# One z product per token tile ahead of the convolution units, and transposes by TensorE in place of transposing DMAs

## The chip, the cores and the metric

One Trainium2 chip, 8 cores. Each core computes one sequence of the batch of 8, with its own copy of the program and the weights; no data passes between cores. The metric is the device time of the slowest core in microseconds; lower is better.

## What is computed

For each sequence x of 2048 tokens and 1024 features: a layer norm, then a state-space mixer and a mixture of 8 experts (top 2) on the same normalised tokens, and both are added to x.

```python
xn = _layernorm(x)
x = x + mixer(xn) + experts(xn)

# mixer
z, xBC, dt = split(xn @ in_proj_w)          # 2048, 2048 + 128 + 128, 32 columns
xBC = silu(causal_conv4(xBC, conv_w) + conv_b)
x_part, B, C = split(xBC)                   # 32 heads of 64, state 128
dt = softplus(dt + dt_bias)
state = state * exp(-exp(A_log) * dt) + (x_t * dt_t) outer B_t
y_t = state . C_t
y = (y + x_part * D) * silu(z)
out = (y * rsqrt(mean(y ** 2) + EPS) * norm_w) @ out_proj_w

# experts
logits = xn @ gate_w.T
w, sel = top_k(logits, 2); w = softmax(w)
out = sum over the two of w * (xn @ expert_w[sel].T)
```

## The kernel before

Each engine runs an order written out by hand (`prog_tensor`, `prog_scalar`, `prog_vector`, `prog_gpsimd`, `prog_sync`); semaphores tie them. The SP queue and the GpSimd (POOL) queue issue the DMAs in the order of their programs.

**Head.** 16 token tiles of 128 tokens are loaded (XR), VectorE takes the statistics, GpSimd the reciprocal root, and the tile is normalised into XNT by ScalarE (`normalise`, L1063) or, for tiles 8, 10, 12 and 14, by GpSimd (L679). TensorE turns each tile into XN (`xn_transpose`, L773), which ScalarE or VectorE evacuates, and makes the 40 columns of steps and gates (`dt_gate`, L786). All tiles are also stored to xnd, from where the expert stage gathers them.

**Projection.** Convolution unit n (`x_proj`, 36 of them, L805) is 16 matmuls: 128 channels by 1024 tokens. ScalarE copies it (XB) and starts the sum (ACC, L1090), VectorE adds the three other taps (`x_conv`, L1238), ScalarE takes the silu (`x_silu`) and it is stored, channels first, to sxd (the first two channel tiles, B and C, stay in SBUF as BFM and CFM). `unit(n)` takes first the first halves of 8 channel tiles, then the second. A z product (`z_proj`, 64 of them, L826) is 8 matmuls, 128 tokens by 512 columns; ScalarE takes the silu and it is stored to szd. `z_after(n)` says how many are done after unit n: one per unit up to unit 7, two per unit from unit 8 on. PA has two halves for units (unit n waits for `acc0` of n-2), PZ two banks for z products. VectorE also computes, behind the convolutions of units 7, 8, 11 to 16 and 18, the steps, the top two, the ranks and the one-hot tiles with which tokens are sorted by expert. GpSimd loads projection weights (WT, 8 buffers, cast from fp32), z weights (WZ) and the expert weights (WE, 64 loads, two per unit), each behind a unit's `xh_mm`.

**Expert stage.** 39 slots of 128 tokens, each of one expert. GpSimd gathers a slot's tokens into XST (3 buffers; buffer 2 lies where the last x rows are staged, so slot 2 waits for their store), TensorE turns them with 8 bf16 transposes (`slot_transpose`, L914), ScalarE evacuates to XTT (L1176), TensorE makes 16 matmuls (`slot_expert`, L934), VectorE scales (L1454), and the result is stored. The 8 transposes of slot s+1 stand ahead of the matmuls of slot s. Between them ScalarE casts the output weights.

**Scan.** 16 chunks of 128 tokens: state update (`p_half`), outputs (`y_half`), gating on VectorE, 16 transposes of the gated rows (`y_transpose`, L1012) and the output product of the chunk before (`out_proj`, L1031, 32 matmuls). The x rows of a chunk come from sxd by a transposing DMA of the SP queue into SX (`chunk_x`, L542), and B's transposed form BTM by one such DMA (L577) when everything is stored. PTB is the PSUM room of all transposes, two halves of 1024 bf16 columns.

## Time and profile before

| | us |
|---|---|
| median of 3 runs | 653.54 (650.47 to 655.76) |
| span of the profiled execution, slowest core | 650.7 |
| spans of the 8 cores in it | 643.1 to 650.7 |
| TensorE busy | 600.2 |
| VectorE busy | 419.3 |
| ScalarE busy | 336.4 |
| GpSimd busy | 192.7 |

Busy time is the time in which an engine shows at least one instruction; register, semaphore and DMA-issuing instructions are not counted. Matmuls are pipelined: the pitch from one group's start to the next is what it costs, the duration of a single one is longer. A wait for several semaphores is put down to the one that came last.

### The profile page before, as it was taken

The page shows a single profiled execution, that of the slowest core. Times are in us where ns is not written, and L with a number is a line of the kernel's source. Part 1 is how long each engine was busy: PE and PEld are TensorE (multiplying, and loading weights), DVE is VectorE, ACT ScalarE, POOL GpSimd, SP SyncE. Part 2 cuts the span into 40 slices and gives each one's busy share as a digit, 9 for nine tenths or more (in the row PEclk, how much of TensorE's full clock was granted, in tenths as well). Part 3 has the DMA queues.
Part 4 walks back from the last instruction along what each step waited for, and adds up shares of the span by engine and source line. Part 5 has one row for each costly group of instructions (what it writes and reads, how often), then busy time and mean ns, then how long its engine had stood idle before and what let it go on. Part 6 is the DMA issues. An engine that isn't in the chain of part 4 may idle for free.

```text
span 650.7 us, 11239 instructions; the slowest of 8 cores (643.1 to 650.7 us)
## 1 busy us (share of the span) xinstructions
PE 600.2 (92%) x3374; PEld 293.9 (45%) x3374; DVE 419.3 (64%) x454; ACT 336.4 (52%) x420; POOL 192.7 (30%) x244
## 2 busy tenths in 40 slices
PE   1856989999999999997999999999699999999997
PEld 0523534445444444443555555554244444444443
DVE  4449777599965645643333333335789898998984
ACT  3745769665466566564455522221454445454452
POOL 3569613111122210032222222220424334243330
PEclk9978989999999999999999999999799999999999
DMA  8998599999999998457998747552899999999973
GB/s 234 248 232 255 114 181 178 189 185 192 182 214 169 172 181 194 129 133 165 265 301 249 251 141 156 172 127 100 228 184 193 252 219 232 209 238 264 190 211 123
DMA packets 88488, 127.74 MB, mean 196 GB/s; under 512 B 41776, under 2 KB 50224, under 8 KB 87920
## 3 DMA queue, kind: packets, MB, share of 16 engines
q1 hardware_dynamic: 69200, 82.63, 46.9%
q0 software_dynamic: 19232, 44.39, 40.9%
q8 instruction: 32, 0.52, 0.3%
q14 instruction: 24, 0.20, 0.1%
HBM read 104.27 MB, written 39.58 MB: 221 GB/s over the span
## 4 chain that ended last, share of the span: by engine, by line
PE 68%; DVE 12%; DMA 6%; DVEq 5%; issue 4%; ACT 3%; SPq 1%; another core or an unknown queue 0%; ACTq 0%; POOLq 0%
PE PA L934 20%; PE PZ L1031 13%; PE PA L805 12%; PE PZ L826 12%; DVE ACC L1238 6%; DMA XR<-x 5%; PE PT L914 3%; PE PA L999 2%; PE PA L974 2%; PE PA L969 2%; PE PA L993 2%; PE PT L1012 1%; DVE S L1482 1%; DVEq L1519 1%; ACT ACC L1090 1%
## 5 line engine op out<-in xcount | busy, mean ns | idle before, releaser
L1238 DVE SCALAR_TENSOR_TENSOR ACC<-XB,CF,ACC 128x1024 f32<-128x1024 bf16 x108 | 139.2, 1290 | 66.7 <-ACT ACC L1090 61.2
L934 PE MATMUL PA<-WE,XTT 128*128 x624 | 141.1, 379 | 1.8 <-ACT XTT L1176 1.6
L805 PE MATMUL PA<-XN,WT 128*128 128x512 bf16 x576 | 135.0, 388 | 1.1 <-ACT XN L1069 0.6
L826 PE MATMUL PZ<-WZ,XN 128*128 128x512 bf16 x512 | 119.4, 386 | 0.4 <-ACT ZST L1107 0.3
L1454 DVE TENSOR_SCALAR YST<-PA,WSL 128x1024 bf16<-128x1024 f32 x39 | 50.1, 1284 | 104.1 <-PE PA L934 91.2
L1031 PE MATMUL PZ<-WOUT,GTT 128*128 128x512 bf16 x512 | 113.1, 379 | 1.0 <-ACT GTT L1199 0.9
L934 PEld LDWEIGHTS PA<-WE,XTT 128*128 128x128 bf16 x624 | 59.6, 98 | 66.8 <-issue 2.6
L805 PEld LDWEIGHTS PA<-XN,WT 128*128 128x128 bf16 x576 | 57.0, 100 | 70.7 <-issue 7.8
L1176 ACT COPY XTT<-PT 128x1024 bf16<-128x1024 bf16 x39 | 39.5, 1012 | 84.0 <-PE PT L914 84.0
L826 PEld LDWEIGHTS PZ<-WZ,XN 128*128 128x128 bf16 x512 | 50.1, 99 | 61.4 <-issue 4.1
L1031 PEld LDWEIGHTS PZ<-WOUT,GTT 128*128 128x128 bf16 x512 | 50.0, 98 | 61.6 <-issue 1.9
L653 POOL DMA_INDIRECT XST<-xnd,IDX x39 | 38.1, 978 | 125.2 <-PE PT L914 91.8
L1192 ACT CAST YB<-PA 128x1024 bf16<-128x1024 f32 x32 | 32.4, 1012 | 53.9 <-PE PA L999 53.9
L623 POOL DMA_DIRECT2D WE<-we x64 | 34.3, 542 | 84.8 <-PE PA L805 84.1
L1204 ACT ACTIVATE SQJ<-GG 128x2048 bf16<-128x2048 bf16 x16 | 30.6, 1912 | 42.4 <-DVE GG L1503 42.4
L1090 ACT ACTIVATE ACC<-PA,CF 128x1024 f32<-128x1024 f32 x36 | 43.8, 1215 | 0.0
L1100 ACT ACTIVATE SXF<-ACC 128x1024 bf16<-128x1024 f32 x32 | 34.0, 1061 | 13.5 <-DVE ACC L1238 13.3
L1482 DVE TENSOR_TENSOR S<-PA,WST 128x1024 bf16<-128x1024 f32 x30 | 36.6, 1220 | 4.7 <-PE PA L974 3.6
L1087 ACT CAST XB<-PA 128x1024 bf16<-128x1024 f32 x36 | 36.4, 1012 | 0.0
L1107 ACT ACTIVATE ZST<-PZ 128x512 bf16<-128x512 f32 x64 | 35.3, 599 | 0.5 <-DMA szd<-ZST 0.5
L1199 ACT COPY GTT<-PT 128x1024 bf16<-128x1024 bf16 x32 | 32.5, 1018 | 1.2 <-PE PT L1012 1.2
L773 PE MATMUL PT<-CB,XNT 128*128 128x128 bf16 x128 | 12.3, 253 | 21.8 <-ACT XNT L1063 13.6
(145 smaller groups left out, 614.2 us busy)
## 6 DMA issues: line engine op xcount, KB each, us to landing
WE<-we POOLq DMA_DIRECT2D x64, 256.0 KB, 9.4
ysd<-YST SPq DMA_DIRECT2D x39, 256.0 KB
XR<-x SPq DMA_DIRECT2D x16, 512.0 KB, 17.7
szd<-ZST SPq DMA_DIRECT2D x64, 128.0 KB, 8.4
sxd<-SXF SPq DMA_DIRECT2D x32, 256.0 KB, 7.1
WOS<-wo SPq DMA_DIRECT2D x16, 512.0 KB
SZ<-szd SPq DMA_DIRECT2D x16, 512.0 KB
XC<-x SPq DMA_DIRECT2D x16, 512.0 KB, 9.1
```

The costliest lines, as they stand in the source:

```text
L653: e.indirect_dma_start(out=XST[s % 3][:], out_offset=None, in_=xnd, in_offset=bass.IndirectOffsetOnAxis(ap=IDX[:, s:s + 1], axis=0)).then_ ...
L805: li = e.matmul(PA[:, (n % 2) * 1024 + j * 512: (n % 2) * 1024 + (j + 1) * 512], WT[b][:, k * 128:(k + 1) * 128], XN[:, k * L + half * D + ...
L826: li = e.matmul(PZ[:, b * 512:(b + 1) * 512], XN[:, k * L + c * 128:k * L + (c + 1) * 128], WZ[blk % 2][:, k * 512:(k + 1) * 512], start=( ...
L934: li = e.matmul(PA[:, (s % 2) * 1024 + j * 512: (s % 2) * 1024 + (j + 1) * 512], XTT[s % 2][:, k * 128:(k + 1) * 128], WE[k][:, bass.ds(fi ...
L1031: li = e.matmul(PZ[:, j * 512:(j + 1) * 512], GTT[c % 2][:, k * 128:(k + 1) * 128], WOUT[:, k * D + j * 512: k * D + (j + 1) * 512], start ...
L1087: e.copy(XB[b][:, 4:1028], ps).then_inc(xb_ev, 1)
L1090: e.activation(ACC[b][:], ps, AF.Identity, scale=CF[:, C_CW + ft * 4:C_CW + ft * 4 + 1], bias=CF[:, C_CB + ft:C_CB + ft + 1]).then_inc(acc ...
L1107: e.activation(ZST[u % 4][:], PZ[:, z_bank(u) * 512:(z_bank(u) + 1) * 512], AF.Silu).then_inc(z_ev, 1)
L1176: e.copy(XTT[s % 2][:], tpb(("slot", s), True)).then_inc(st_ev, 1)
L1238: li = e.scalar_tensor_tensor(ACC[b][:], XB[b][:, 4 - t:1028 - t], CF[:, C_CW + ft * 4 + t:C_CW + ft * 4 + t + 1], ACC[b][:], ALU.mult, AL ...
L1454: e.tensor_scalar(YST[s % 2][:], PA[:, (s % 2) * 1024:(s % 2 + 1) * 1024], WSL[:, s:s + 1], None, ALU.mult).then_inc(e_ev, 1)
L1482: e.tensor_tensor(v3(S[(c + 1) % 2][:, sl], 32), v3(PA[:, 0:1024], 32), mid(WST[:, c * NH:(c + 1) * NH], 32, NH), ALU.mult).then_inc(s_new, 1)
```

## The change

- `unit(n)` is now n // 2, n % 2: both halves of a channel tile follow each other, so 4 weight buffers (WT) do instead of 8.
- Head: all 16 tiles are loaded one after the other and normalised by ScalarE; VectorE evacuates all of them. TensorE makes z product c (first weight block) behind the gates of tile c, before any convolution unit. These 16 are stored by GpSimd. The steps and gates go to a room in PA instead of PZ.
- Projection: 42 z products are spread over the 36 units, 6 stand behind them. The expert loads start with unit 0 and are ordered anew.
- Expert stage: a slot's tokens are read as fp32 words of two bf16 features, so 4 fp32 transposes (with an fp32 identity that is loaded over a mask of the constants) take the place of 8. They stand between the first matmuls of the slot before, behind k = 0, 1, 2 and 3. XTT is then read with a stride of two elements, and the expert weights' rows are permuted on the host to match.
- The transposing DMAs are gone. B is turned by TensorE in two steps ahead of slots 17 and 20. x rows are loaded untransposed, 256 tokens at a time (`pair_x`, XF), and turned by TensorE: chunks 0 and 1 ahead of slots 25, 27, 29 and 31, chunk 2 at the start of the scan, chunk c+3 in the middle of `out_proj(c)`. ScalarE evacuates them to SX (two buffers).
- `skip_x(0)` moves from behind slot 35 to behind the last slot; DTX, XD, YST get other rooms.

```diff
+BT_AFTER = [17, 20]
+XT_AFTER = [25, 27, 29, 31]
+NZL = 6
+NWT = 4
 def unit(n):
-    if n < 16:
-        return n % 8, n // 8
-    return 8 + (n - 16) // 2, (n - 16) % 2
+    return n // 2, n % 2
 def z_after(n):
-    return 6 + 2 * (n - 7) if n >= 8 else max(n - 1, 0)
+    return NCH + (NZU - NZL - NCH) * (n + 1) // NXU
...
+            def pair_x(p):
+                b, nth = xf_of(p)
+                if p == 0:
+                    all_stored()
+                    e.wait_ge(wo_cast, 16)
+                if p == 2:
+                    e.wait_ge(e_mm, NSLOT)
+                if p == 1:
+                    e.wait_ge(x_tr, 4)
+                if p >= 4:
+                    e.wait_ge(x_tr, 4 * p - 8)
+                e.dma_start(
+                    out=v3(XF[b][:], 16),
+                    in_=sxd.rearrange("(a q) t -> q a t", q=128)[
+                        :, :, p * 256:(p + 1) * 256]
+                ).then_inc(xf_ld[b], 16)
...
-            all_stored()
-            e.dma_start_transpose(out=v3(BTM[:], NCH), in_=BFM[:]
-                                  ).then_inc(btm_ld, 16)
...
+            e.dma_start(out=WDG[:], in_=d["wdg"]).then_inc(wdg_ld, 16)
+            z_weights(0)
+            for c in range(NCH):
+                if c >= 5:
+                    store_z(c - 5)
                 rstd_of(c)
                 shift_of(c)
+                if c == 8:
+                    proj_weights(0)
+                if c == 12:
+                    z_weights(1)
+                if c == 14:
+                    proj_weights(1)
...
-            for c in range(8):
+            for c in range(4):
                 xn_transpose(c)
                 if c >= 1:
                     dt_gate(c - 1)
-                if c == 4 or c == 5:
-                    x_proj(c - 4, [0])
+            for c in range(NCH):
+                if c >= 3:
+                    dt_gate(c)
+                z_proj(c)
+                if c == 2:
+                    xn_transpose(4)
+                if 3 <= c < NCH - 2:
+                    xn_transpose(c + 2)
...
+            def x_transpose(c, h):
+                b, nth = xf_of(c // 2)
+                e.wait_ge(xf_ld[b], 16 * nth)
...
+                for j in range(8):
+                    o_ = (h * 8 + j) * 256 + c % 2 * 128
+                    li = e.transpose(dst[:, j * 128:(j + 1) * 128],
+                                     XF[b][:, o_:o_ + 128], ident)
+                li.then_inc(x_tr, 1)
+            def slot_transpose(s, b):
+                if b == 0:
+                    e.wait_ge(xs_ld[s % 3], 16 * (s // 3 + 1))
+                    tp_wait(e, ("slot", s))
+                dst = tpb(("slot", s))
+                li = e.transpose(dst[:, b * 128:(b + 1) * 128],
+                                 XSTP[s % 3][:, b * 128:(b + 1) * 128],
+                                 ident32)
...
+                xt = XTT[s % 2][:].rearrange("p (b t i) -> p b i t", b=4, i=2)
                 for k in range(NK):
                     for j in range(2):
...
-                            XTT[s % 2][:, k * 128:(k + 1) * 128],
+                            xt[:, k // 2, k % 2, :],
...
+                    if k < 4 and s + 1 < NSLOT:
+                        slot_transpose(s + 1, k)
...
+                    if k == 8 and j == 0 and c + 3 < NCH:
+                        x_transpose(c + 3, 0)
+                        x_transpose(c + 3, 1)
...
-            normalise(0)
-            for c in range(8):
-                if c < 7:
-                    normalise(c + 1)
-                xn_out(c)
+            for c in range(NCH):
+                normalise(c)
+                if c >= 3:
+                    z_out(c - 3)
+            dt_out(0)
+            for u in range(NCH - 3, NCH):
+                z_out(u)
+            dt_out(1)
```

## Rows read from the trace of the kernel before

**Rows 1.** Windows of core 4: us, busy by engine, PEclk, DMA share, GB/s.

```profile
0.00:94.00 94.00, 61.35 (x434) 32.63 (x435) 58.48 (x80) 56.55 (x77) 51.98 (x74) 0.91 0.89 211
94.00:290.00 196.00, 195.65 (x949) 90.58 (x948) 134.20 (x170) 122.97 (x184) 37.59 (x67) 1.00 0.93 179
300.10:455.40 155.30, 152.72 (x937) 78.69 (x938) 54.57 (x45) 56.09 (x55) 35.19 (x37) 1.00 0.70 194
469.90:640.20 170.30, 165.51 (x938) 81.38 (x937) 153.57 (x144) 87.15 (x90) 61.43 (x59) 1.00 1.06 219
```

**Rows 2.** Waits of TensorE before 97 us: total, times, longest.

```profile
PE PT L773 <- ACT XNT L1063: 13.6, 3, 10.0
PE PT L773 <- POOL XNT L679: 8.2, 2, 6.1
```

**Rows 3.** The chain that ended last: start us, us, what.

```profile
10.22 32.20 DMA XR<-x
...
121.52 0.86 PE PT L836 x2
```

**Rows 4.** Timeline of TensorE: start us, us, engine, line, what [idle before].

```profile
90.09 0.36 PE L786 MATMUL PZ<-WDG,XN 128*128 128x40 bf16 x8 [2.83 <-ACT XN L1069]
90.32 3.38 PE L826 MATMUL PZ<-WZ,XN 128*128 128x512 bf16 x8
...
97.18 3.62 PE L826 MATMUL PZ<-WZ,XN 128*128 128x512 bf16 x16
100.64 3.62 PE L805 MATMUL PA<-XN,WT 128*128 128x512 bf16 x16
...
290.35 3.62 PE L826 MATMUL PZ<-WZ,XN 128*128 128x512 bf16 x16
```

**Rows 5.** Timeline, tile 9: VectorE's statistics, ScalarE's normalisation.

```profile
31.59 0.69 DVE L1225 BATCH_NORM_STATS2 BST<-XR 128x6 f32<-128x512 f32 x1 [1.94 <-DMA XR<-x]
...
34.86 1.24 ACT L1063 ACTIVATE XNT<-XR,NB,RSTD 128x1024 bf16<-128x1024 f32 x1 [4.25 <-POOL NB L641]
```

**Rows 6.** Landing times of z weight loads (L619), then projection weight loads (L613).

```profile
DMA to landing us min/median/max: 11.3/12.1/16.0
...
DMA to landing us min/median/max: 5.6/9.5/21.0
```

**Rows 7.** Timeline of TensorE at the start of the expert stage.

```profile
300.12 3.70 PE L934 MATMUL PA<-WE,XTT 128*128 x16 [1.56 <-ACT XTT L1176]
306.14 0.61 PE L914 MATMUL PT<-CB,XST 128*128 128x128 bf16 x8 [2.31 <-DMA XST<-xnd,IDX]
```

**Rows 8.** Timeline of VectorE, then its convolutions grouped over 94 to 180 us.

```profile
93.06 0.17 DVE L1269 TENSOR_SCALAR ANEG<-ANEG 128x32 f32<-128x32 f32 x1
...
174.01 7.92 DVE L1238 SCALAR_TENSOR_TENSOR ACC<-XB,CF,ACC 128x1024 f32<-128x1024 bf16 x6
...
182.80 4.00 DVE L1238 SCALAR_TENSOR_TENSOR ACC<-XB,CF,ACC 128x1024 f32<-128x1024 bf16 x3
...
L1238 DVE SCALAR_TENSOR_TENSOR ACC<-XB,CF,ACC 128x1024 f32<-128x1024 bf16 x32 | 41.0, 1284 | 10.6 <-ACT ACC L1090 8.9
```

**Rows 9.** Timeline of TensorE in a slot of the expert stage.

```profile
346.38 0.61 PE L914 MATMUL PT<-CB,XST 128*128 128x128 bf16 x8
346.82 1.46 PE L934 MATMUL PA<-WE,XTT 128*128 x6
```

**Rows 10.** Line L836, the fp32 segment product: its weight loads, ns min/median/max.

```profile
L836 PEld LDWEIGHTS PT<-DTA,CF x2: 190/190/190, 121.1 to 121.4; 128*128 128x128 f32 x2
```

**Rows 11.** Page, costliest groups: weight loads of the expert matmuls.

```profile
L934 PEld LDWEIGHTS PA<-WE,XTT 128*128 128x128 bf16 x624 | 59.6, 98 | 66.8 <-issue 2.6
```

**Rows 12.** The chain in the scan.

```profile
469.99 6.91 PE PZ L1031 x32
...
489.88 0.89 PE PT L1012 x16
...
631.38 7.07 PE PZ L1031 x32
```

More of the change, by code:

```diff
@@ L136, in build_nc @@
         cb_ld = sem("cb_ld")
+        id32_ld = sem("id32_ld")
         wdg_ld = sem("wdg_ld")
-        wt_ld = [sem("wt_ld%d" % i) for i in range(8)]
+        wt_ld = [sem("wt_ld%d" % i) for i in range(NWT)]
         wz_ld = [sem("wz_ld%d" % i) for i in range(2)]
@@ L158, in build_nc @@
         sx_st = [sem("sx_st%d" % i) for i in range(4)]
-        btm_ld = sem("btm_ld")
+        bt_tr = sem("bt_tr")
+        bt_ev = sem("bt_ev")
         z_mm = sem("z_mm")
         z_ev = sem("z_ev")
+        z0_st = [sem("z0_st%d" % i) for i in range(4)]
         z_st = [sem("z_st%d" % i) for i in range(4)]
@@ L192, in build_nc @@
         wo_cast = sem("wo_cast")
-        sx_ld = [sem("sx_ld%d" % i) for i in range(3)]
+        xf_ld = [sem("xf_ld%d" % i) for i in range(3)]
+        x_tr = sem("x_tr")
+        sx_ev = sem("sx_ev")
         sz_ld = [sem("sz_ld%d" % i) for i in range(3)]
@@ L293, in build_nc @@
               for i in range(NCH)]
-        WT = [at("WT%d" % i, NK * 128, BF16, room(i, 4)) for i in range(8)]
+        WT = [at("WT%d" % i, NK * 128, BF16, room(i, 4)) for i in range(NWT)]
         XNT = [at("XNT%d" % i, D, BF16, room(i % 8, 6 + i // 8))
@@ L352, in build_nc @@
         ACC = [at("ACC%d" % i, D, F32, p + i * 4096) for i in range(2)]
-        YST = [at("YST%d" % i, D, BF16, p + i * 4096) for i in range(2)]
+        YST = [at("YST%d" % i, D, BF16, p + i * 2048) for i in range(2)]
+        DTXO = p + 4096
         p += 8192
@@ L396, in build_nc @@
         ident = CB[:, B_ID:B_ID + 128]
+        ident32 = CF[:, C_MSEG:C_MSEG + 128]
+        XSTP = [t[:].bitcast(F32) for t in XST]
         def v3(ap, a):
@@ L501, in prog_sync @@
                         ).then_inc(id_ld, 16)
-            for c in range(1, 8):
+            for c in range(1, NCH):
                 tokens(c)
@@ L506, in prog_sync @@
                         ).then_inc(cb_ld, 16)
-            for c in range(8, NCH):
-                tokens(c)
-            for c in range(10):
+            for c in range(NCH):
                 store_tokens(c)
             for n in range(NXU + 1):
-                if n < 6:
-                    store_tokens(10 + n)
                 if n >= 1 and n - 1 in sx_no:
@@ new lines, in prog_gpsimd @@
+                if c == 12:
+                    z_weights(1)
+                if c == 14:
+                    proj_weights(1)
+            for u in range(NCH - 5, NCH):
+                if u == NCH - 3:
+                    proj_weights(2)
+                    proj_weights(3)
+                store_z(u)
+            e.wait_ge(xn_act, NCH)
+            for n in range(NXU + 1):
+                if n >= 1:
+                    e.wait_ge(xh_mm, n)
+                if n % 2 == 0 and NWT <= n // 2 + 3 < 18:
+                    proj_weights(n // 2 + 3)
+                if n == 3:
@@ L795, in x_proj @@
                 e.wait_ge(wt_ld[b], 16 * nth)
+                if n == 1:
+                    e.wait_ge(dl_ev, 2)
                 if n >= 2:
                     e.wait_ge(acc0, n - 1)
-                if half == 0:
-                    e.wait_ge(xn_ev, 4 * (parts[-1] + 1))
-                else:
-                    e.wait_ge(xn_ev, 12)
-                    e.wait_ge(xn_evd, 4)
                 for k in range(NK):
-                    for j in parts:
+                    for j in range(2):
                         li = e.matmul(
@@ L875, in slot_ids @@
                 li.then_inc(ids_mm, 1)
-            for c in range(8):
+            for c in range(4):
                 xn_transpose(c)
@@ L946, in slot_expert @@
                 li.then_inc(e_mm, 1)
-            slot_transpose(0)
+            e.wait_ge(id32_ld, 16)
+            for b in range(4):
+                slot_transpose(0, b)
             for u in range(z_after(NXU - 1), NZU):
@@ L1409, in ids_out @@
                                 ).then_inc(ids_ev, 1)
-            for c in range(12):
-                stats(c)
+            for c in range(NCH + 2):
+                if c < NCH:
+                    stats(c)
+                if c >= 2:
+                    xn_out(c - 2)
             e.wait_ge(cf_ld, 16)
@@ L1442, in products_out @@
                         e.wait_ge(sx_st[i], 16 * 8)
-                    for i in range(4):
-                        e.wait_ge(z_st[i], 16 * 16)
+                    for u in range(NZU - 4, NZU):
+                        z_stored(e, u)
                 e.tensor_tensor(v3(GT[:, q4 * 512:(q4 + 1) * 512], 4),
@@ L1643, in make_inputs @@
                                 .reshape(16, 128, D)),
[L1644 removed]
+        we=np.ascontiguousarray(we.reshape(NE, 4, 128, 2, D)
+                                .transpose(0, 2, 1, 3, 4)
                                 .reshape(NE, 128, NK * D)),
```

291 lines of the change are left out of this document (131 added, 160 removed).

## The prediction, made before the result was known

> **What bounds the kernel now.** I read the stretches by stage first [rows 1], then who TensorE waits for before 97 us [rows 2], then the chain and the timelines inside each stage. To be seen: TensorE is busy 61 of the first 94 us, at a clock of 0.91, then almost without a gap: 195.65 of 196 us to the end of the projection, 152.7 of 155.3 in the expert stage, 165.5 of 170.3 in the scan [rows 1]. So behind the head TensorE's own instructions set the time, and each one added or removed counts in full unless it lands in one of the few gaps. In the head it waits for normalised tokens, 13.6 and 8.2 us [rows 2], and those wait for the x tiles: the chain stands on their load until 42.4 us, which is tile 11 [rows 3].
>
> **The profiled execution** has a span of 650.7 us. I work against that and carry the difference over to the median of the runs, 653.5 us (2.8 us more).
>
> **Head.** Now, at 97.2 us, TensorE has done 9 conv units (0 to 8) and 6 z products [rows 4]. Afterwards each token tile is followed by one z product, and conv unit 0 starts when z product 15 is done. Call that moment H. It comes from two sides. By the tiles: tile 11 is there at 42.4 us; four more are 2.1 MB at the 211 GB/s of [rows 1], 10 us, less a little because two weight tiles ride along instead of six: about 51 us. From the start of a tile's statistics to the end of its normalisation it took 31.59 to 36.10 us, 4.5 us [rows 5]; then transposes 0.45, evacuation 0.7 and two gates with two z products, 2 x 2.0: 51 + 4.5 + 5.2 = 60.7 us. By TensorE: the first z weights are issued at about 2 us rather than 25; such a load took 11.3 to 16.0 us [rows 6], so 18 us. A tile is a z product 1.73, transposes 0.45, a gate 0.23 [rows 4], 2.43 us with its seams; 16 of them are 39 us, plus some 3 us because the engine starts at half clock (the z product at 90.3 us took 3.38 us; 16 matmuls at full clock 3.46 [rows 4]): 60 us. I take **H = 61**. Bounds: 57 (weights at 14 us) and 96 (18 + 16 x 4.86, at half clock throughout). GpSimd now stores z(c-5) ahead of tile c's statistics, so a late z product would hold back later tiles; with TensorE less than three tiles behind none is late. VectorE takes over all XN evacuations (0.7 us each) and idles enough in the head. The ring of 4 projection weights instead of 8 is filled 6 units (33 us) ahead, against 21.0 us at worst for such a load [rows 6]: hidden; if not, unit n waits.
>
> **Projection (H to the first expert matmul, now at 300.12 us [rows 7]).** From 97.18 to 290.35 us [rows 4] lie 27 units of 3.45 and 54 z products of 1.73, 186.5 us; the rest of the 193.2, 6.7 us, is segment, rank and id products, which stay. TensorE's work after H: 36 x 3.45 + 48 x 1.73 + 6.7 + slot transposes 0.3 = 214.1, so 275 us if nothing waits.
> But something will. Today a unit has two z products beside it, 6.9 us, and VectorE needs 3.96 (six conv instructions, two units, took 7.92 us [rows 8]). Afterwards it has 42/36 = 1.17 z products, 5.5 us. Units 7 to 18 also carry VectorE's work for steps, ranks and routing: from 93.06 to 182.80 us lie 11 convolutions (43.5 us) and 10.6 us of idle, so that work is 89.7 - 43.5 - 10.6 = 35.6 us [rows 8]. Over twelve units VectorE needs 12 x 3.96 + 35.6 = 83.1 us. TensorE needs 12 x 6.9 + 6.7 = 89.5 today and so covers it; afterwards 12 x 3.45 + 14 x 1.73 + 6.7 = 72.3. TensorE can be two units ahead at most (two halves of PA, two z banks), so **some 11 us of new waiting** appear at units 11 to 20. Bounds: 5 (the run-ahead takes two units' slack) and 16 (the table loads of the exponentials come on top, when VectorE has no air). After unit 35 two z products come as now, but six more instead of two; z product 60 waits for the evacuation behind silu 35: +2. First expert matmul: 275 + 11 + 2 = **288 us, 12 us earlier**. The 2.31 us for slot 2's gather [rows 7] go with the expert stage, since the gather gets 10 us more.
>
> **Expert stage, now 155.3 us [rows 1].** A slot is 16 matmuls, 3.46, and 8 bf16 transposes, 0.44 (346.38 to 346.82) [rows 9]. The eight go, four fp32 ones come, each between matmuls. The trace has no fp32 transpose. From below: like a bf16 one of the same 128 columns, 0.056. From above: an ordinary fp32 product of 512 columns, two instructions, took 0.86 [rows 3]; a quarter is 0.215. A transpose only moves data (the bf16 ones write bf16 into PSUM), so I take it near the first, 0.07 with a little for the load between. The load of an fp32 stationary tile shows 190 ns [rows 10] against 98 ns for a bf16 one [rows 11]; both fit behind the 216 ns matmul ahead. Sum: 39 x 3.45 + 39 x 4 x 0.07 + B and x transposes (48 x 0.056) = 134.6 + 10.9 + 2.7 = 148.2, **-7 us**; with the bounds 146.0 and 170.8.
> Beside this stands a rule. The rows give 0.056 to 0.215 and no more. The Trainium skill, *TensorE: Matmul & The Clock Gate*, section Terms, says that transpose mode on trn2 is four times faster for FP32; by it the stage is 145.7, by the ordinary product 170.8.
> ScalarE's evacuation (1.0 us) now starts after k = 3, with 1.7 us of matmuls left: hidden; if not, each slot waits.
>
> **Scan, now 170.3 us from the first output product to the last [rows 1].** 14 chunks of x are turned by TensorE, 16 transposes each, 0.89 us [rows 12]: 12.5 us. Chunk 2's lie in a gap at the start (-0.6). From the first output product (469.99) to the fifteenth (631.38) it took 161.4 us; pure work is 14 x (6.91 + 0.89 + 3.45) = 157.5 [rows 12]. The 3.9 us between are VectorE's (busy 153.6 of 170.3 [rows 1]); a period of 12.1 instead of 11.25 us gives it air, so I take back 3. ScalarE gets two evacuations more per chunk (2.0 us); it is busy 87 of 170 [rows 1]. The x loads run a pair ahead, and the transposing loads leave the sync queue: nothing on the path. Chunk 0's skip product moves behind the last slot: 0.4. Sum **+9.3 us** (bounds 8 and 13).
>
> **Sum.** -12 - 7 + 9.3 = -9.7: 641 us in the profile's terms, **643.8 us** as the median.
>
> **Rivals.**
> 1. *Slower: an fp32 transpose costs like an fp32 product.* Place: between the matmuls of each slot. With t for one, the whole sum is -20.7 + 156 t; it turns at t = 0.133 us. At 0.215 it is +12.8: 666 us. For: the only fp32 products in the trace [rows 3]. Against: they multiply. Chance 0.14.
> 2. *The loads don't hide.* The matmul behind a transpose has only 56 ns for its own weight load, now read with a stride of two elements. With 98 ns more [rows 11], t = 0.154: +3.3, 657 us. Chance 0.12. The Trainium skill, same page, section Weight-path perf modes, has the fast weight load off for FP32 and on for strided 2-byte columns: by that only the load behind the 216 ns matmul gets longer, and the 190 ns agree in direction.
> 3. *The head stays slow.* If waits keep TensorE at half clock, as at 90.3 us [rows 4], H is 70 (a third of the tiles) to 96: 653 to 679 us. For: the clock is 0.91 over the head [rows 1]. Against: z products now fill the gaps. Chance 0.12.
> 4. *The expert weights are late*: the same 64 loads in a stage 12 us shorter, with the DMA engines already 0.93 busy [rows 1]. The projection's gain is gone: 656 us. Chance 0.04.
>
> **How the numbers follow.** The forecast holds 0.58, with its own range 632 to 651 (H 57 to 64, waiting 5 to 16, t 0.056 to 0.1, scan 8 to 13, not all at one end). About 1% (6.5 us) is what a measurement of this kernel tells from no change, so faster means under 647. Faster: 0.55 of the forecast. Within 1%: 0.03 of the forecast, 0.10 of rival 2, 0.05 of rival 3, 0.02 of rival 4: 0.20. Slower: 0.14 + 0.02 + 0.07 + 0.02 = 0.25. The range takes the forecast, rival 2 and the lower part of rival 3: 632 to 662, leaving out rival 1 and the worst heads.
>
> **What would show it.** Head: conv unit 0 starts near 61 us with 16 z products before it, most at full clock. Projection: VectorE without idle time over units 7 to 18, TensorE waiting some 11 us behind ScalarE; none, or 20 us, makes that term wrong. First expert matmul near 288. Expert stage: a slot is 3.45 + 4t; 3.7 us is the forecast, 4.1 rival 2, 4.3 rival 1. Scan: a period near 12.1 us without VectorE waits. A head at half clock or a slot over 4.0 us would make the prediction wrong.

## The result, and the profile after

| | before | after |
|---|---|---|
| median us | 654.54 (4 runs) | 679.75 (4 runs, 677.51 to 694.75) |
| profiled execution, slowest core | 650.7 | 678.2 |
| its cores | 643.1 to 650.7 | 673.3 to 678.2 |

The change makes the kernel slower: ratio 1.039 [1.034, 1.044], where 643.8 us and a gain were forecast. In the execution that took 694.75 us the cores of one die ran at a lower clock, and it is not in the ratio. The profiled execution after is read on core 3, its slowest.

Windows by stage, the same view as [rows 1]: head, projection, expert stage, scan.

```profile
0.00:71.00 71.00, 44.90 (x384) 25.60 (x385) 34.64 (x65) 29.32 (x35) 30.60 (x76) 0.95 0.95 251
71.00:285.00 214.00, 203.56 (x966) 92.95 (x965) 163.50 (x195) 142.48 (x213) 45.50 (x83) 0.98 0.94 171
301.70:476.10 174.40, 166.25 (x840) 85.66 (x839) 54.64 (x46) 59.86 (x59) 33.08 (x35) 0.99 0.61 173
490.90:668.00 177.10, 175.83 (x1146) 93.01 (x1145) 154.34 (x144) 111.03 (x116) 56.31 (x62) 1.00 0.71 204
```

The difference of the two spans is 27.5 us. Taken from the moments of the first expert matmul, the last one and the last output product, it lies so:

| us | before, core 4 | after, core 3 | difference | forecast |
|---|---|---|---|---|
| conv unit 0 behind 16 z products | - | 71.0 | | 61 |
| first expert matmul | 300.1 | 301.7 | +1.6 | -12 |
| first to last expert matmul | 155.0 | 174.4 | +19.4 | -7 |
| from there to the last output product | 191.7 | 198.4 | +6.7 | +9.3 |

The cores differ, and core 4 of before reaches its first expert matmul last of all. In the means over the eight cores the three differences are +3.8, +17.7 and +8.5 us. Nearly all of the loss is in the expert stage; beside it, the gain of the projection did not come. Four readings of the profile after say where to look.

**Head.** Timeline of TensorE, core 3:

```profile
25.83 6.89 PE L826 MATMUL PZ<-WZ,XN 128*128 128x512 bf16 x24
...
51.08 1.24 PE L826 MATMUL PZ<-WZ,XN 128*128 128x512 bf16 x5 [0.95 <-ACT ZST L1144]
...
65.05 3.57 PE L826 MATMUL PZ<-WZ,XN 128*128 128x512 bf16 x8 [3.90 <-ACT ZST L1144]
68.41 0.47 PE L794 MATMUL PA<-WDG,XN 128*128 128x40 bf16 x8
68.72 2.49 PE L826 MATMUL PZ<-WZ,XN 128*128 128x512 bf16 x8
71.04 3.62 PE L810 MATMUL PA<-XN,WT 128*128 128x512 bf16 x16
```

Waits of core 3 before 75 us (total, times, longest):

```profile
POOL szd L681 <- ACT ZST L1144: 16.1, 5, 5.7
...
ACT ZST L1144 <- DMA szd<-ZST: 5.9, 2, 4.2
PE PZ L826 <- ACT ZST L1144: 4.8, 2, 3.9
```

All x tiles are there at 40.5 us, earlier than the 51 assumed, and the first z weights at 18.9, about as assumed (18). But the first z product starts at 25.83, as four tiles are turned ahead of it. Then z products wait for their bank, the bank for ScalarE, and ScalarE for a staging buffer whose store has not landed. The store behind the long stall was issued at 51.49 and took 12.7 us; the second megabyte of z weights, issued at 49.98, was under way until 63.9. GpSimd's stores issued from 48 to 60 us:

```profile
DMA to landing us min/median/max: 7.5/11.0/12.7
```

Behind such a stall a z product takes 3.57 us instead of 1.89: half clock, 1.2 instead of 2.4 GHz.

**Projection.** Waits of core 3 from 75 to 301 us:

```profile
ACT SXF L1137 <- DVE ACC L1288: 27.1, 10, 5.2
...
PE PZ L826 <- ACT ZST L1144: 6.1, 3, 3.2
PE PT L871 <- DVE HOTV L1442: 6.0, 4, 2.4
```

These 12.1 us are the new waiting. 10.4 of them stand where some 11 were forecast, behind VectorE, directly or by way of ScalarE, which itself waits for VectorE's sums (first line). The other 1.7 us stand ahead of z product 60, where 2 were forecast.

**Expert stage.** The chain through one slot of core 3, then ScalarE's timeline in the same slot:

```profile
360.79 0.11 PE PT L944
360.90 1.73 PE PA L966 x8
362.63 0.12 issue
362.75 0.68 PE PA L966 x2
363.44 0.16 PE PT L944
```

```profile
361.05 1.01 ACT L1209 COPY XTT<-PT 128x1024 bf16<-128x1024 bf16 x1 [2.29 <-PE PT L944]
```

A slot takes 4.3 us: 3.45 of matmuls, four fp32 transposes at a pitch of 0.11 (360.09 to 360.20 between the starts of transpose and next matmul), and a seam, time lost where two slots meet: 0.12 of issue, a first pair that takes 0.68 instead of 0.43, and 0.05 more at the first transpose. The raw records of TensorE's sequencer (the part that reads its instructions and waits for semaphores) in this seam: it is done with the slot before at 360.79 and has the semaphore of the evacuation at 362.10. Then come a register load from 362.20 (299 ns), two address instructions from 362.56 on, the first weight load at 362.72, three more address instructions and the second weight load at 363.03. The last matmul of the slot before started at 362.25, so the next could have started at 362.47. Before, a slot took 3.90 (3.46 + 0.44 of [rows 9]).

Ahead of the transposes of slot 37 (counted from 0) comes one long wait. TensorE's timeline, then SyncE's and GpSimd's issues, then the chain:

```profile
458.92 0.68 PE L966 MATMUL PA<-WE,XTT 128*128 x2 [0.18 <-issue]
463.12 0.44 PE L944 MATMUL PT<-CF,XST 128*128 128x128 f32 x1 [3.52 <-DMA XST<-xnd,IDX]
```

```profile
447.65 0.38 SPq L559 DMA_DIRECT2D XF<-sxd  x1
...
449.11 0.94 POOL L670 DMA_INDIRECT XST<-xnd,IDX  x1 [3.43 <-PE PT L944]
```

```profile
449.11 13.77 DMA XST<-xnd,IDX
```

The gather issued at 449.11 meets the 1 MB load of x rows (`pair_x(1)`), issued at 447.65, which takes 15.8 us to land. It takes 13.8 us itself; those issued at 427 and 432 took 3.3 to 3.4.

**Scan.** The chain, one chunk:

```profile
515.34 3.45 PE PZ L1072 x16
518.79 0.89 PE PT L934 x16
519.68 3.45 PE PZ L1072 x16
...
524.86 0.89 PE PT L1050 x16
...
527.48 0.65 PE PZ L1072 x3
```

A period is 12.14 us, as forecast (12.1), without a wait.

### The profile page after: what moved, and what is told of

Its sections match the earlier page's. It is cut to its first block, busy times and chain, and to the rows that moved or that the text cites. A ratio compares the mean times of both kernels' runs of the same rounds, so it can differ in the third digit from the quotient of the medians.

```text
span 678.2 us, 11593 instructions; the slowest of 8 cores (673.3 to 678.2 us)
## 1 busy us (share of the span) xinstructions
PE 623.1 (92%) x3490; PEld 312.3 (46%) x3490; DVE 428.4 (63%) x468; ACT 359.8 (53%) x444; POOL 169.9 (25%) x261
## 4 chain that ended last, share of the span: by engine, by line
PE 75%; DMA 8%; DVE 8%; issue 3%; DVEq 3%; ACT 2%; POOL 1%; SPq 0%; ACTq 0%; POOLq 0%
PE PA L966 20%; PE PZ L1072 16%; PE PA L810 13%; PE PZ L826 11%; DVE ACC L1288 4%; DMA szd<-ZST 3%; PE PT L944 3%; DMA XR<-x 2%; DMA XST<-xnd,IDX 2%; PE PT L934 2%; PE PA L1038 2%; PE PA L1032 2%; PE PA L1013 2%; PE PT L1050 2%; PE PA L1008 2%
## 5 line engine op out<-in xcount | busy, mean ns | idle before, releaser
L966 PE MATMUL PA<-WE,XTT 128*128 x624 | 163.8, 381 | 4.6 <-issue 2.4
L826 PE MATMUL PZ<-WZ,XN 128*128 128x512 bf16 x512 | 124.6, 391 | 11.1 <-ACT ZST L1144 11.0
L810 PE MATMUL PA<-XN,WT 128*128 128x512 bf16 x576 | 131.8, 382 | 0.0
L1072 PE MATMUL PZ<-WOUT,GTT 128*128 128x512 bf16 x512 | 115.2, 379 | 0.9 <-ACT GTT L1246 0.9
L966 PEld LDWEIGHTS PA<-WE,XTT 128*128 128x128 bf16 x624 | 61.1, 98 | 65.6 <-issue 25.3
L1144 ACT ACTIVATE ZST<-PZ 128x512 bf16<-128x512 f32 x64 | 37.2, 593 | 20.8 <-PE PZ L826 15.0
L1220 ACT COPY SX<-PT 128x1024 bf16<-128x1024 bf16 x32 | 31.0, 1016 | 30.1 <-PE PT L934 30.1
L944 PE MATMUL PT<-CF,XST 128*128 128x128 f32 x156 | 43.4, 281 | 3.5 <-DMA XST<-xnd,IDX 3.5
```

The source lines that it names most:

```text
L810: li = e.matmul(PA[:, (n % 2) * 1024 + j * 512: (n % 2) * 1024 + (j + 1) * 512], WT[b][:, k * 128:(k + 1) * 128], XN[:, k * L + half * D + ...
L826: li = e.matmul(PZ[:, b * 512:(b + 1) * 512], XN[:, k * L + c * 128:k * L + (c + 1) * 128], WZ[blk % 2][:, k * 512:(k + 1) * 512], start=( ...
L944: li = e.transpose(dst[:, b * 128:(b + 1) * 128], XSTP[s % 3][:, b * 128:(b + 1) * 128], ident32)
L966: li = e.matmul(PA[:, (s % 2) * 1024 + j * 512: (s % 2) * 1024 + (j + 1) * 512], xt[:, k // 2, k % 2, :], WE[k][:, bass.ds(first + j * 512 ...
L1072: li = e.matmul(PZ[:, j * 512:(j + 1) * 512], GTT[c % 2][:, k * 128:(k + 1) * 128], WOUT[:, k * D + j * 512: k * D + (j + 1) * 512], start ...
L1144: e.activation(ZST[u % 4][:], PZ[:, u % 2 * 512:(u % 2 + 1) * 512], AF.Silu).then_inc(z_ev, 1)
```

## The experiments

Moments are given over the eight cores of a run. U0 is conv unit 0's start, E the first expert matmul, X the time from there to the last one, S from the last one to the last output product.

| kernel | U0 | E | X | S | median us | ratio to before |
|---|---|---|---|---|---|---|
| changed kernel | 68.5 to 71.8 | 299 to 302 | 170.3 to 175.7 | 198.4 to 199.2 | 679.75 | 1.039 [1.034, 1.044] |
| s_bf16_batch | 68.9 to 71.8 | 300 to 303 | 158.8 to 165.0 | 197.5 to 199.7 | 669.54 | 1.025 [1.021, 1.029] |
| s_fp32_batch | 66.9 to 72.5 | 298 to 304 | 154.3 to 162.3 | 197.5 to 199.2 | 667.88 | 1.023 [1.018, 1.029] |
| s_bf16_woven | 69.7 to 71.8 | 300 to 303 | 169.2 to 175.6 | 197.5 to 199.2 | 681.15 | 1.044 [1.038, 1.049] |
| s_fp32_early | 69.1 to 72.0 | 300 to 303 | 156.0 to 165.1 | 197.5 to 199.2 | 668.65 | 1.024 [1.019, 1.030] |
| s_fp32_hoist | 68.5 to 72.0 | 298 to 303 | 158.7 to 165.4 | 197.5 to 199.2 | 672.34 | 1.030 [1.025, 1.035] |
| x_pair1_36 | 67.0 to 72.1 | 297 to 304 | 168.9 to 169.8 | 197.5 to 199.2 | 676.73 | 1.034 [1.023, 1.045] |
| p_spread | 66.1 to 71.9 | 285 to 292 | 169.1 to 175.3 | 197.5 to 199.2 | 671.75 | 1.026 [1.016, 1.036] |
| h_zw1_early | 69.7 to 71.6 | 299 to 303 | 169.6 to 175.6 | 197.9 to 199.2 | 681.80 | 1.042 [1.031, 1.052] |
| h_act_store | 66.0 to 71.3 | 295 to 304 | 168.8 to 176.3 | 197.5 to 199.3 | 679.95 | 1.042 [1.036, 1.049] |
| h_act_start | 63.2 to 67.4 | 293 to 297 | 169.2 to 177.1 | 197.7 to 200.0 | 678.87 | 1.041 [1.034, 1.047] |
| h_tok_late | 56.8 to 62.3 | 292 to 299 | 168.9 to 174.7 | 197.5 to 199.2 | 675.45 | 1.035 [1.029, 1.041] |
| b_head_proj | 69.3 to 71.6 | 300 to 303 | 152.2 to 156.6 | 187.3 to 193.7 | 654.79 | 1.003 [1.000, 1.005] |
| b_all | 66.8 to 70.5 | 288 to 291 | 154.8 to 157.1 | 197.6 to 199.2 | 651.61 | 0.999 [0.996, 1.001] |
| b_all2 | 56.8 to 61.7 | 288 to 294 | 154.7 to 156.1 | 197.5 to 199.3 | 653.69 | 1.002 [1.000, 1.005] |
| b_best | 57.4 to 61.5 | 286 to 293 | 152.9 to 154.7 | 188.6 to 193.0 | 643.44 | 0.986 [0.982, 0.990] |
| b_no_late | 64.6 to 67.5 | 285 to 290 | 152.7 to 160.2 | 187.4 to 191.1 | 640.95 | 0.982 [0.977, 0.987] |
| b_act_all | 63.7 to 66.4 | 285 to 288 | 153.0 to 154.6 | 186.8 to 194.1 | 640.27 | 0.981 [0.976, 0.986] |

### The slot: word size or place

**s_bf16_batch** and **s_bf16_woven**: bf16 transposes, as before, in a batch ahead of a slot's matmuls, and woven in pairs.

```diff
-                li = e.transpose(dst[:, b * 128:(b + 1) * 128],
-                                 XSTP[s % 3][:, b * 128:(b + 1) * 128],
-                                 ident32)
+                for q in (2 * b, 2 * b + 1):
+                    li = e.transpose(dst[:, q * 128:(q + 1) * 128],
+                                     XST[s % 3][:, q * 128:(q + 1) * 128],
+                                     ident)
```

```diff
 # s_bf16_batch and s_fp32_batch only
             for s in range(NSLOT):
+                if s + 1 < NSLOT:
+                    for b in range(4):
+                        slot_transpose(s + 1, b)
...
-                    if k < 4 and s + 1 < NSLOT:
-                        slot_transpose(s + 1, k)
```

> The changed kernel with the slot part undone: 8 bf16 transposes of slot s+1 in one batch ahead of the matmuls of slot s, no stride in XTT; everything else as changed. In the changed kernel a slot takes 4.35 us: 3.45 for matmuls, 4 x 0.11 for fp32 transposes and 0.46 of idle time where two slots meet. Both theories (the place of the transposes, the fp32 words) expect about 3.90 us per slot, an expert stage of 158 us (155.3 + 2.7 for the B and x transposes) instead of 174.6, and 661 to 664 us in all instead of 679.8. If the time stays over 670, the slot part is not what costs.

> The changed kernel with 8 bf16 transposes again, but in the places of the fp32 ones, two behind each of k = 0 to 3; no stride in XTT. Theory of the place: 3.45 + 0.45 + some 0.45 idle where slots meet = 4.3 to 4.35 us per slot, 679 us. Theory of the fp32 words: 3.9 us per slot, 662 us.

With the word size undone and the woven place kept, the stage stays as long as in the changed kernel; with the place undone too it is 12 us shorter (means 173.2 and 161.0). **s_fp32_batch** is the fourth corner, fp32 words in the batch's place:

> The changed kernel with one thing moved: the four fp32 transposes of the next slot's tokens stand in a batch ahead of the 16 matmuls of a slot, instead of one behind each of its first four pairs. Against s_bf16_batch (eight bf16 transposes in the same place: expert stage 158.8 to 165.0 us) this prices the word size alone. Theory (both take the same time, as a 128x128 fp32 transpose takes 0.11 us and a bf16 one 0.056, so 4 x 0.11 = 8 x 0.056): expert stage 158 to 165 us, as there, time 666 to 671. Rival 1 (fp32 words as in the forecast, at 0.07 each, save 0.17 us a slot): expert stage 6 us shorter, 153 to 159. Rival 2 (fp32 costs more where it stands in a row, as by weight loads of 0.14 to 0.19 us that nothing covers): 0.2 us a slot more, 166 to 173.

Its slot takes 3.89 us where that of s_bf16_batch takes 3.90, and its stage is as long or a little shorter (means over the cores 159.4 and 161.0). So the place costs the slot its time, and four fp32 transposes cost what eight bf16 ones cost.

**s_fp32_early** puts a transpose behind each of the first four of the 16 matmuls, so the evacuation starts four matmuls earlier; **s_fp32_hoist** leaves them and only moves the register load ahead of the wait.

```diff
 # s_fp32_early
-                    if k < 4 and s + 1 < NSLOT:
-                        slot_transpose(s + 1, k)
+                        if k < 2 and s + 1 < NSLOT:
+                            slot_transpose(s + 1, 2 * k + j)
 # s_fp32_hoist
-                e.wait_ge(st_ev, s + 1)
                 reg = e.alloc_register("slot%d" % s)
                 e.reg_load(reg, ESI[0:1, s:s + 1])
+                e.wait_ge(st_ev, s + 1)
```

> The changed kernel with its four fp32 transposes behind the first four matmuls of a slot (k = 0 and 1) instead of behind k = 0 to 3: the evacuation gets two more pairs of matmuls (0.86 us) as cover. Theory of the place (the evacuation of XTT and then the register load of the next slot's expert come too late): the idle time where slots meet goes, 3.45 + 0.44 = 3.89 us per slot, 662 us in all. Theory of the fp32 words (their loads and the stride of two cost it): still 4.35 us, 680 us.

> The changed kernel with the register load of a slot's expert moved ahead of the wait for XTT's evacuation. Register load and first address arithmetic stood 0.6 us behind that wait in the trace. Theory of the place: the idle time shrinks by the 0.3 us of the load, 4.05 us per slot, 668 us. Theory of the fp32 words: no change, 680 us.

The first edit takes the whole seam away, the second all but 0.09 us: a slot of s_fp32_hoist is 3.98 us. The chain of s_fp32_early on core 4 (L904 are the G products, outside the slot's own work), then the seam of s_fp32_hoist on the same core:

```profile
351.34 2.59 PE PA L966 x12
353.93 0.22 PE PT L904 x4
354.15 0.22 PE PA L966
354.37 0.11 PE PT L944
354.48 0.21 PE PA L966
```

```profile
358.57 0.01 issue
358.59 0.38 PE PA L966
358.96 0.16 PE PT L944
```

In s_fp32_early there is no "issue" any more, and a slot is 3.89 us, as before (3.90). The two mechanisms are one seam seen from its two ends. In the changed kernel evacuation, semaphore, register load and addresses need 1.85 us in a row, from the end of the last transpose (360.90) to the first matmul of the next slot (362.75), and the second matmul waits for addresses once more; the matmuls behind the last transpose gave 1.73.

The stage is only 12.6 and 11.0 us shorter in the mean in these two runs, not 39 times 0.42. Slots with other products in them lose less (4.5 against 4.3 us where x is turned), and the long wait for a gather is still there, 0.8 us longer than in the changed kernel.

**x_pair1_36** issues the second x load behind slot 36 instead of 33 (`if s == 36: pair_x(1)`).

> The changed kernel with the second load of x rows (1 MB in pieces of 512 bytes) issued ahead of slot 36 instead of slot 33, behind most gathers. In the changed kernel a gather issued behind it takes 10 us and more, TensorE waits up to 3.5 us in slot 37 and runs its next matmuls at half clock. Theory that this load delays the gathers: the wait for a gather goes, 3 to 5 us less in the expert stage. Rival: the load is only needed later and comes too late for chunk 2, so that the start of the scan takes what the slots give; or the gathers are slow by themselves: no gain.

All cores now have 168.9 to 169.8 us where they had 170.3 to 175.7: the load did hold up the gathers, by 1 to 6 us, most on the cores that set the end. No core waits for a gather any more, and S is as before. With the seam gone too (b_all, below, which otherwise differs only ahead of this stage) the mean is 155.9 instead of 169.3, so the seam is worth 13.4 us.

### The projection

**p_spread** gives units 7 to 18 more z products and leaves three for the end instead of six.

```diff
-NZL = 6
+NZL = 3
-    return NCH + (NZU - NZL - NCH) * (n + 1) // NXU
+    return NCH + (n + 1) + sum(1 for i in (7, 8, 11, 12, 13, 14, 15, 16, 17)
+                               if i <= n)
```

> The changed kernel with the z products spread otherwise: two instead of one behind the units 7, 8 and 11 to 17, where VectorE has its extra work, 45 instead of 42 in all, and 3 instead of 6 behind the last unit. Theory of VectorE's excess: the waiting of units 8 to 19 (from 112 to 197 us TensorE is idle for some 10 us and at half clock for 3.4 us) shrinks to 3 or 4 us, the first expert matmul comes 6 to 9 us earlier, near 294 us. Rival (fixed waits for tables and one-hot tiles): no gain, since the excess moves to other units.

TensorE's waits from 75 to 292 us on core 3:

```profile
PE PZ L827 <- ACT ZST L1145: 3.4, 1, 3.4
...
PE PT L872 <- DVE HOTV L1443: 1.0, 1, 1.0
```

4.4 us remain of 12.1, and the first expert matmul comes about 10 us earlier with the same TensorE work and the same U0. The waiting was there for the reason that the forecast gave, and the clock comes back with it: over 112 to 200 us on core 3 it is 1.00 instead of 0.96.

### The head

**h_zw1_early** issues the second megabyte of z weights behind tile 6 instead of 12 (`if c == 6: z_weights(1)`). **h_act_store** has ScalarE issue the first 16 z stores, right behind each evacuation, instead of GpSimd:

```diff
 # in prog_scalar, z_out(u)
                              ).then_inc(z_ev, 1)
+                if u < NCH:
+                    e.wait_ge(z_ev, u + 1)
+                    e.dma_start(out=szd[u, :, 0:512], in_=ZST[u % 4][:]
+                                ).then_inc(z0_st[u % 4], 16)
```

> The changed kernel with the second z weight load issued at tile 6 instead of tile 12 (33 us instead of 50 us). In the changed kernel TensorE waits 4.8 us in z products 9 and 14 for ScalarE, which waits for stores of z rows that GpSimd issued behind 1 MB of weights, and restarts at half clock: convolution unit 0 starts at 71 us. Theory of the stores behind the weights: these waits go, unit 0 starts at 64 to 66 us, and the time falls by 4 to 6 us. Rival (the tiles bound the head): the earlier weights delay the last x tiles and unit 0 starts at 71 us or later, no gain.

> One part of the head moved, all else as in the changed kernel: ScalarE issues the store of each of the first 16 z products itself, right behind the evacuation that it stores, on a DMA queue of its own, instead of GpSimd, whose queue holds the second megabyte of z weights ahead of the stores. Theory (the head is late by stores that queue behind weights): ScalarE's waits for szd in the head (5.9 us) go, TensorE's waits on ZST before 75 us (4.8 us) and the half clock behind them go, conv unit 0 starts at 64 to 67 us instead of 71, and the whole is 3 to 6 us shorter than the changed kernel, 672 to 676. Rival (the stores are slow because the load of the weights holds the DMA engines, not because of their place in a queue): unit 0 stays at 69 to 71 and the time at 677 to 680.

Neither helps: the stall moves with the weights (in h_zw1_early it is one wait of 5.8 us at 50.9), and a queue of its own leaves the stores as slow. Waits of h_act_store, core 3, before 75 us, then its DMA issues on core 1 (KB each, median us to landing):

```profile
ACT ZST L1134 <- DMA szd<-ZST: 9.2, 3, 4.4
```

```profile
xnd<-XNT SPq DMA_DIRECT2D x16, 256.0 KB, 15.3
...
szd<-ZST ACTq DMA_DIRECT2D x16, 128.0 KB, 8.6
```

The stores take no less time (8.6 us against 7.7 in the changed kernel), with the 16 DMA engines 0.95 busy over the head there. The Trainium skill, *DMA: Bandwidth & Descriptors*, section Issuing engines are not separate DMA queues, says that transfers started by different engines run on the same 16 DMA engines and interleave; this run agrees.

**h_act_start** adds to it that z product c follows as soon as tile c is turned; **h_tok_late** adds to that the 16 token stores (4 MB) behind conv units 0 to 7.

```diff
 # h_act_start
-            for c in range(4):
-                xn_transpose(c)
-                if c >= 1:
-                    dt_gate(c - 1)
+            xn_transpose(0)
+            xn_transpose(1)
             for c in range(NCH):
-                if c >= 3:
-                    dt_gate(c)
+                dt_gate(c)
                 z_proj(c)
-                if c == 2:
-                    xn_transpose(4)
-                if 3 <= c < NCH - 2:
+                if c < NCH - 2:
                     xn_transpose(c + 2)
 # h_tok_late, in the loop over conv units
+                if n < 8:
+                    store_tokens(2 * n)
+                    store_tokens(2 * n + 1)
```

> The run before this one (ScalarE issues the first 16 z stores), and z product c is started as soon as token tile c is turned instead of behind four tiles: the order of TensorE is T0, T1, then gate c, z product c, transposes of tile c+2. Theory (the four-tile run-up wastes TensorE time from about 12 to 26 us): the first z product starts at 14 to 17 us instead of 25.8, but the next ones wait for tiles that land at about 2 us each, until the last at 40.5; what is gained is what the last z products are ahead, 2 to 5 us more: unit 0 at 60 to 64 us, the whole 668 to 673. Rival (the last token tile at 40.5 us and the products behind it set the end of the head, and the clock does not rise for a TensorE that waits between tiles): unit 0 within 1 us of the run before.

> h_act_start (ScalarE issues the first 16 z stores, z products start as soon as their tile is turned), and the 16 stores of normalised tokens (4 MB), which stood on SyncE's queue in the head, are issued two by two behind conv units 0 to 7. Theory (the head is bound by bytes: 18.5 MB before 75 us with the DMA engines over 90% busy, so that every store and load takes 8 to 20 us to land): waits for szd stores fall from 11.0 to under 4 us, unit 0 starts at 58 to 62 us instead of 63 to 67, the whole 665 to 674. Rival (TensorE's clock and the arrival of the 16 token tiles set it, and the token stores lie in the shadow of these): unit 0 at 63 to 67 still, the time within 2 us of h_act_start's 678.9.

The early start is worth some 4 us at U0 and at E against h_act_store (means 65.2 for 69.2 and 295.7 for 299.9). It hardly shows in the median, as the slowest core of that run had the longest expert stage (177.1 us, 4.3 of them a wait for a gather as above). Without the token stores U0 comes at 57 to 62 us, 5 us earlier than in h_act_start, so their bytes are part of what delays the head. But E is no earlier (mean 295.7 in both), and the stall has only moved: ScalarE's waits behind 57 us in h_tok_late, core 3:

```profile
ACT ZST L1130 <- DMA szd<-ZST: 17.9, 6, 4.8
```

In h_act_start the same line reads 9.3; over the cores the means are 13.0 and 9.5. From 100 to 150 us TensorE is busy 40.62 us at a clock of 0.93, where in h_act_start it is busy 46.84 at 1.00.

### The scan

**x_fewer** turns one block of x rows per half instead of eight in chunks 2 to 15 (`for j in range(8 if c < 2 else 1)`), so most x rows of those chunks are missing from its result.

> The changed kernel, but of the 16 transposes of an x chunk only 2 are made for chunks 2 to 15, so 14 x 14 = 196 transposes of x are left out (the x rows of these chunks are then not turned). Theory that each of them stands on TensorE's path: 196 x 0.056 = 10.9 us less, except what VectorE then adds: the stretch from the last expert matmul to the last output matmul falls from 198.5 us towards 188 to 191 (189 in the kernel before). Rival (a part of them was hidden, or the loads of x are what costs): less than 5 us.

S is 187.4 to 189.3, some 10 us less, as the removed transposes are worth (14 x 14 x 0.056 = 10.9), and the ratio to before is 1.025 [1.013, 1.036].

### Parts put together

**b_head_proj** is the kernel before with the first part of the change alone (units, z products, stores, weight rooms; hunks of the diff above), slots, B and x as before. **b_all** is the changed kernel with early transposes, hoisted register load, p_spread, x_pair1_36 and h_act_store.

> The kernel before with the first part of the change alone: one z product per token tile first, conv units behind, the new spread of z products, four rooms of projection weights. The slot tokens are turned as bf16 in one batch, and B and x are turned by the transposing loads, as before. Theory (from the changed kernel, where this part ends at 301.7 against 300.1): first expert matmul at 299 to 302, expert stage 154 to 157, scan 188 to 193, time within 1% of before, 652 to 660. Rival 1 (the gap of 24 us in the changed kernel comes in part from the first part, as by transfers pushed late): above 662. Rival 2 (the first part is a gain that the turned B and x hide): below 648.

> The changed kernel with all that the runs before showed: the register load of a slot ahead of its wait, the four fp32 transposes behind the first four of the 16 matmuls, the second x load behind slot 36 instead of 33, z products spread so that units 7 to 18 take more of them, the first 16 z stores issued by ScalarE. Theory (the gains add): first expert matmul at 285 to 289, expert stage 152 to 156, scan 197 to 199, span 638 to 648, time 643 to 652, at most 1.5% under the kernel before. Rival (the gains of early transposes and of the hoisted load are one and the same, and the gathers stay late): expert stage 158 to 163, time 652 to 658.

The first part alone is worth nothing: 1.003 [1.000, 1.005]. Its expert stage has the length of before, so the 19 us of loss in that stage come from the second part. b_all brings X back to 155 to 157 and E to 288 to 291, and is only level with the kernel before: what the projection gains the scan pays. S is 198.4 in the mean against 189.6 in b_head_proj, 8.8 us more, the cleanest measure of what turning x on TensorE costs.

**b_best** and **b_all2** repair b_head_proj and b_all with what stood above: both have p_spread, h_act_start and h_tok_late.

> The kernel before with the first part of the change alone, as in b_head_proj, and with that part repaired: z products spread so that units 7 to 18 take more of them, z products started as their tile is turned, the first 16 z stores by ScalarE, token stores behind conv units 0 to 7. Slots, B and x as in the kernel before. Theory (the first part was worth what was forecast once the waits are out of it): unit 0 at 58 to 66 us, first expert matmul at 278 to 288 (b_head_proj 301.5, less 10 for the spread, less 5 for the start, less 0 to 8 for the bytes), stages behind as in b_head_proj, 152 to 157 and 188 to 193, time 633 to 644, 1.5 to 3% under the kernel before. Rival (expert weights or the transposing loads come late once the first part is shorter, as they are pushed by conv units): the gain comes back as waits in the expert stage, over 160, and the time is 645 to 655.

> b_all (the changed kernel with early transposes, hoisted register load, spread z products, second x load later, first 16 z stores by ScalarE), with z products started as their tile is turned and the token stores behind conv units 0 to 7. Theory: first expert matmul 5 to 10 us ahead of b_all's 288 to 291, the stages behind it as there (155 to 157 and 198 to 199), time 641 to 647. Rival (the gain is lost in the expert stage to weights or tokens that come late): expert stage over 160, time 648 to 653.

b_best beats both kernels. b_all2 gains nothing over b_all: its U0 is 10 us earlier, but E is not (means 290.3 and 289.1), and the stages behind it are as long. The last two ask why: **b_no_late** has the token stores back in the head, **b_act_all** is b_no_late with all 64 z stores issued by ScalarE.

> b_best with the token stores back in the head. Theory (the DMA engines are over 90% busy to 290 us, so the bytes cost the same in either place): unit 0 at 63 to 67 us instead of 57 to 61, first expert matmul at 284 to 292 as in b_best, time within 1% of b_best, 638 to 648. Rival (late token stores are a gain by themselves): first expert matmul above 294, time above 648.

> b_no_late with all 64 z stores issued by ScalarE on its own queue, none by SyncE. Theory (what holds the z stores from 75 us on is partly their place behind token and x stores): TensorE's waits on ZST between 57 and 290 us, 11.5 us in b_best, fall under 4 us, the first expert matmul comes at 278 to 284, time 632 to 639. Rival (stores are slow for want of bandwidth on any queue): within 0.5% of b_no_late.

U0 is 6 us later in b_no_late than in b_best and E 3 to 4 us earlier: the bytes of the token stores cost at least as much behind the head as in it. Windows of b_no_late, core 0, by stage:

```profile
0.00:67.50 67.50, 43.30 (x378) 25.04 (x386) 34.88 (x65) 29.62 (x35) 22.67 (x63) 0.97 0.99 255
67.50:276.20 208.70, 206.60 (x978) 95.65 (x997) 164.03 (x195) 144.91 (x217) 43.46 (x79) 0.99 0.96 181
```

In the projection TensorE is idle 2 of 209 us, where it was idle 10 of 214 in the changed kernel. b_act_all is the same within its interval, with 8.4 us of TensorE's waits on ZST left on core 4 (its forecast was under 4) against 8.8 in b_no_late: a queue of their own does not help the stores. That they want for bandwidth fits the DMA share of 0.96 in the window above, but no run takes bytes out of this stretch to show it. These two are the fastest kernels of the study, 0.982 [0.977, 0.987] and 0.981 [0.976, 0.986]. Their gain is that of the first part, repaired; they hold nothing of the second.

## Why the prediction was wrong, by its own steps

1. **"Conv unit 0 starts at 61 us": failed, 10 us short.** The x tiles came earlier than assumed and the z weights in time; what failed is that z products of 1.73 us would follow each other from 18 us on. The working assumed a start at 18 us where the code turns four tiles first, 25.8; and "with TensorE less than three tiles behind none is late" looked at GpSimd's order but not at the stores' landing. A z store takes 7.7 us (median), up to 12.7 beside a load of z weights, in a head whose DMA engines are 0.95 busy, and with four staging buffers that stops ScalarE and then TensorE, 4.8 us in all. Rival 3 had the size (H 70 and more) with another cause; half clock came with the stalls, not throughout.
2. **"Some 11 us of new waiting": right.** 12.1 us measured where 11 + 2 were forecast; p_spread takes 7.7 of them away and E comes 10 us earlier, as the clock recovers with them. From U0 to E the forecast had 227 us, measured 230.7: what it left out is the half clock behind these waits.
3. **"ScalarE's evacuation (1.0 us) now starts after k = 3, with 1.7 us of matmuls left: hidden": failed, and is the largest miss.** The 1.7 us were right (1.73), but the step priced the evacuation alone. Behind it stand the semaphore, a register load of 0.30 us and the address instructions, all behind the wait in TensorE's order. Before, the 16 matmuls of a slot and the batch of the next stood between an evacuation and its use, and hid all of it. The seam is 0.42 us in a plain slot (4.31 less 3.89) and 13.4 us over the stage; s_fp32_early takes it away, s_fp32_hoist all but 0.09 us a slot.
4. **"I take 0.07" for an fp32 transpose: right mechanism, wrong size.** It is 0.11, twice a bf16 one (0.056) and half of an ordinary fp32 product (0.215). 156 x 0.04 is 6 us, the whole of the gain that the stage was to bring: a batch of four takes the place of a batch of eight at the same price. The row decides against the rule that the prediction set beside it (four times faster for FP32, *TensorE: Matmul & The Clock Gate*, Terms, in the Trainium skill), by which 0.054 was to be expected.
5. **Not foreseen: the x load ahead of the gathers,** 3.5 us and half clock behind it on core 3, together 5 us, and 1 to 6 us over the cores. The prediction said that the x loads put nothing on the path; it looked at the scan and not at the slots in which they are issued.
6. **Scan +9.3: about right.** +6.7 against core 4 of before, +8.5 between the means of the two kernels, +8.8 between b_all and b_head_proj. The period of 12.1 us was met; the cores differ before, 187.7 to 193.7.

The sum: from the forecast's -9.7 it is 10 + 4 (head and rest of the projection), 13 + 6 + 5 (seam, size, gathers), less 2.6 in the scan, 35 us, so +26; the spans show +27.5, and some 2 us of the expert stage have no cause shown. The 0.12 + 0.14 of chance for dearer slots had their causes in the transpose itself, and s_bf16_woven rules those out for the seam. A slot of 4.3 us was the prediction's own sign of rival 1, a transpose at 0.215; that the slot came out at 4.3 is chance, as the transpose took 0.11 and the seam the rest.

What was forecast for the first part, -12 us, is there once its waits are taken out: b_no_late is 12.1 us under the median before (640.95 against 653.09).

## What to carry to other kernels

Where work is moved from ahead of a wait to behind it, count all that stands behind that wait on the same engine before its first useful instruction: here a register load and addresses, up to 0.4 us a slot that the work between evacuation and use had covered, and 13 us over the stage. Issue what doesn't depend on the wait ahead of it. And where, as here, the DMA engines are over 0.9 busy through head and projection, expect little of moving stores between queues or phases: in h_act_store, h_tok_late and b_act_all the stall stayed or moved.

## What the runs showed of the hardware beyond that

- A 128x128 fp32 transpose has a pitch of 0.11 us and a weight load of 140 ns (L944), alone between bf16 matmuls as in a batch. Read as words of two bf16 values it moves 256 features' worth in the time of two bf16 transposes: no gain, no loss.
- Weights read with a stride of two elements (XTT in the changed slot) cost nothing: 98 ns a load, as in [rows 11].
- A store of 128 KB took 7.7 us to land in the head in the median when GpSimd issued it (changed kernel), and 7.7 to 9.8 us when ScalarE did (h_tok_late, h_act_start, core 3).
